# The negated identity moved behind the g tiles in a graph-attention and 30-step feed-forward kernel

## What was changed

The tile `neg_ident` (128 partitions x 512 bytes) is allocated behind `g_lo` and no longer behind `ident`. A tile of the same size, which nothing uses, takes its old place, so that all tiles up to `g_lo` keep their addresses. The three tiles behind it (`x_shift`, `c_less_1`, `rstd_g`) move by 512 bytes. In its new place the negated identity has the same remainder by 512 bytes as the g tiles. Instructions and their order stay as they are.

```diff
         ident = sb("ident", [P, P])
-        neg_ident = sb("neg_ident", [P, P], F32R)
+        spare_id = sb("spare_id", [P, P])
         avg = sb("avg", [P, P])
...
         g_hi = sb("g_hi", [P, GR, UT, CB, P], F32R)
         g_lo = sb("g_lo", [P, GR, UT, CB, P], F32R)
+        neg_ident = sb("neg_ident", [P, P], F32R)
         x_shift = sb("x_shift", [P, HALVES])
         c_less_1 = sb("c_less_1", [P, C])
         rstd_g = sb("rstd_g", [P, UNITS, UT])
```

## What the kernel has to compute

```python
# x: (64, 256, 256) f32, adj: (256, 256)
x = x + gnn(layernorm(x), adj, W, a)          # graph attention, 4 heads

def step(h, _):                                # 30 times
    h = h + 0.01 * jnp.tanh(h)
    h = h * jax.nn.sigmoid(h)
    h = _layernorm(h, ln_w, ln_b)
    h = jnp.einsum('bsc,dc->bsd', h, W) + b
    return (h, None)
x = x + scan(step, layernorm(x), None, length=30)
```

## Baseline

| | us |
|---|---|
| median of 3 runs | 4313.87 (4313.78 to 4315.97) |
| profiled execution, its own time | 4316.51 |
| its span | 4314.7 |
| PE busy | 4231.1 (98%) |
| DVE busy | 4206.0 (97%) |
| ACT busy | 3748.8 (87%) |
| POOL busy | 3396.3 (79%) |
| share of the chain that ended last | PE 95%, ACT 3%, issue 1%, DVE 1% |

### One profiled run, no edit

The page is one execution under the profiler, slowest core; times in us unless marked ns, Lnnn a source line. Parts: engine busy times, 40 slices in busy tenths (PEclk is TensorE's granted clock), DMA queues, the critical chain, the costliest instruction groups (busy, mean ns, idle before and its releaser), DMA issues.

```text
span 4314.7 us, 105817 instructions
## 1 busy us (share of the span) xinstructions
PE 4231.1 (98%) x36300; PEld 4153.1 (96%) x36300; DVE 4206.0 (97%) x8731; ACT 3748.8 (87%) x5698; POOL 3396.3 (79%) x2464
## 2 busy tenths in 40 slices
PE   7999997999999999999999999999999999999999
PEld 6898986999999999999999999999999999999999
DVE  7999996999999989999999999999999899999999
ACT  6999997888888898888888898888888988888887
POOL 1222217998888889988888889988888899888887
PEclk9999998999999999999999999999999999999999
DMA  2222222000000020000000020000000100000001
GB/s 63 83 80 83 83 73 93 0 0 0 0 0 0 0 78 0 0 0 0 0 0 0 10 68 0 0 0 0 0 0 0 39 0 0 0 0 0 0 0 39
DMA packets 87706, 85.54 MB, mean 20 GB/s; under 512 B 4720, under 2 KB 87536, under 8 KB 87664
## 3 DMA queue, kind: packets, MB, share of 16 engines
q1 hardware_dynamic: 87664, 85.08, 6.3%
HBM read 51.51 MB, written 33.55 MB: 20 GB/s over the span
## 4 chain that ended last, share of the span: by engine, by line
PE 95%; ACT 3%; issue 1%; DVE 1%; DMA 0%; SPq 0%; ACTq 0%; POOL 0%; DVEq 0%; POOLq 0%
PE ps L482 59%; PE ps L501 19%; PE ps L429 6%; PE ps L464 3%; PE ps L514 3%; PE ps L406 3%; PE ps L417 2%; ACT state L589 1%; ACT state L617 1%; PE ps L441 1%; PE ps L453 1%; ACT g_hi L612 1%; ACT g_lo L602 0%; DVE x_sb L702 0%; DMA lnb<-in_L_ffn_ln_b 0%
## 5 line engine op out<-in xcount | busy, mean ns | idle before, releaser
L357 POOL TENSOR_TENSOR state<-state,th 128x1024 f32<-128x1024 f32 x960 | 2291.3, 2410 | 54.6 <-ACT th L626 54.6
L482 PE MATMUL ps<-w_hi,g_hi 128*128 128x256 f32 x7680 | 2209.1, 288 | 0.0
L482 PE MATMUL ps<-w_lo,g_hi 128*128 128x256 f32 x7680 | 2127.1, 277 | 0.0
L482 PE MATMUL ps<-w_hi,g_lo 128*128 128x256 f32 x7680 | 2125.3, 277 | 0.0
L808 DVE SCALAR_TENSOR_TENSOR state<-ps,rstd,c_bc 128x256 f32<-128x256 f32 x3712 | 1539.8, 478 | 0.0
L482 PEld LDWEIGHTS ps<-w_lo,g_hi 128*128 128x128 f32 x7680 | 1446.1, 188 | 0.0
L482 PEld LDWEIGHTS ps<-w_hi,g_lo 128*128 128x128 f32 x7680 | 1444.4, 188 | 0.0
L482 PEld LDWEIGHTS ps<-w_hi,g_hi 128*128 128x128 f32 x7680 | 1444.2, 188 | 0.0
L612 ACT ACTIVATE g_hi<-ps 128x1024 fp32r<-128x1024 f32 x960 | 989.7, 1031 | 472.9 <-PE ps L501 472.8
L798 DVE BATCH_NORM_STATS2 st<-state 128x6 f32<-128x512 f32 x1920 | 1280.0, 713 | 15.2 <-ACT state L617 15.2
L501 PE MATMUL ps<-ident,state 128*128 128x128 f32 x7680 | 999.3, 273 | 39.8 <-ACT state L617 39.8
(11 more groups left out here) (80 smaller groups left out, 2535.7 us busy)
## 6 DMA issues: line engine op xcount, KB each, us to landing
xin<-in_x SPq DMA_DIRECT2D x64, 256.0 KB, 2.8
xres<-in_x SPq DMA_DIRECT2D x64, 256.0 KB, 2.7
x_scratch<-xres SPq DMA_DIRECT2D x64, 256.0 KB, 2.2
x_sb<-x_scratch SPq DMA_DIRECT2D x32, 512.0 KB, 8.7
out<-x_sb SPq DMA_DIRECT2D x32, 512.0 KB, 2.9
gw<-in_L_gnn_W SPq DMA_DIRECT2D x1, 256.0 KB, 2.6
a_bc<-in_L_gnn_a SPq DMA_DIRECT2D x1, 256.0 KB, 4.1
adj_i<-in_adj SPq DMA_DIRECT2D x1, 256.0 KB, 4.4
```

The source lines that it names most:

```text
L357: nc.gpsimd.tensor_tensor(state[:, j], state[:, j], th[:, j % TR], ALU.add).then_inc(f_u, 1)
L482: last = nc.tensor.matmul(ps[:, q + t // 2, t % 2 * C:(t % 2 + 1) * C], g[:, r, t, c], w[:, c], start=(c == 0 and n == 0), stop=(c == CB - ...
```

## Timing with the edit

The edit cost 0.69% of the run time.

The kernel with the change took 4350.47 us (median of 14 executions, 4325.80 to 4401.01) against 4313.68 us before (median of 14, 4313.31 to 4315.97): ratio 1.0069, 95% interval 1.0051 to 1.0086. The ratio also leaves out the one execution at 4401 us, which counts as a slow one by its length alone. The forecast was 4313 us with a range of 4304 to 4319 us.

The account below looks back on a forecast made before the run. The prediction took TensorE to bound the kernel where the change acts. A possible 6 to 10 us saving, partly taken back by VectorE, became 0 to -3 us, likeliest about -1 us: 4313 us, range 4304 to 4319 us.

Parts of the forecast that it names:

- The weight load: Load of the negated identity at its old address: 188 ns, exactly as from a g tile, so no visible cost.
- The saving if the address is the reason: At the 960 subtracting products: an excess of 6 to 10 ns each would go, 6 to 10 us in all.
- take back part of any gain: VectorE's next-state work, waiting for the products with almost no free time, would absorb some saving; no separate size given.
- The way to the other side: Subtracting product's two operands share a remainder by 512: 12 ns x 960 = 12 us more, 4326 us; chance of slower 0.13.
- 114 ns as the products' fixed pace: From a unit's second product to the subtracting one: 23 intervals in 2.62 us, 114 ns each, the base for the excess.
- TensorE bounds the kernel: Where the change acts, once the last stage runs: TensorE holds 95% of the chain of waits.

## Looking back

### Why the prediction was wrong

**The main cause.** The change gives the stationary operand of the subtracting product another byte address: its remainder by 512 goes from 128 to 448, that of g_hi, g_lo and state. With it TensorE's products g x w, 24 in each unit, can hold either of two paces, some 113.5 ns or 118 ns from one start to the next, through the 232 units of a batch of 240 that run without a wait; with the old remainder they hold only the quick one there. A slow batch, one at 118 ns, takes 24.6 us more than a quick one. The first measurement had 26 slow batches in 56, so 1 to 4 in each execution, and that is the 4350 us against 4314. The address was shown to be the cause by three single changes: the new place with remainder 128 took 4314.7 us and with 384 took 4313.9 us, both like the kernel before, while the old place with remainder 448 gave the same steps as the change, executions at 4301, 4327 and 4353 us, 24.6 us a slow batch. That the pace is a state handed on was shown by reading one subtracting product in eight from an operand with remainder 128: 4303.1 and 4303.3 us in two measurements, no slow batch in 20 executions.

**How the state passes on**, counted from the starts in the ten traces, at each subtracting product with no wait right before or behind it. From the quick pace to the slow one: never, in none of the kernels. From the slow pace, with the operand at remainder 128 or 384: to the quick one in 12 cases of 12. With remainder 448: it stayed slow in 939 cases and turned quick in 12. These 12 are not spread over the batches. TensorE waits only in the first units of a batch, at the edge to the one before. All 12 are the first such product behind the last of these waits, which 19 batches left slow: 12 turned quick and 7 stayed slow. Further on the slow pace outlived every product with remainder 448, 932 cases of 932. Behind a wait of TensorE the next unit was slow in 13 to 25 cases of 26, by trace (before: 25; the change: 23, 13 and 16). So with remainder 448 a batch's pace is open twice, at the last wait of its edge and at the first subtracting product behind it, and then holds to the end; what decides it there the runs do not show. With 128 or 384 that product made it quick every time.

**The weight load.** The prediction saw that the load from the old place takes 188 ns, as one from a g tile, and took this to mean that the old place costs nothing. The 188 ns were true and no sign of the cost: the load of the negated identity takes 188 ns at both paces. What changes is how the following products settle. Their distances, behind the long first one of 201 ns, are 122, 116, 114 and then 113 ns before; 116, 114 and 113 ns in a quick batch after; 118, 118, 118 ns and so on in a slow one. One kind of load does show the pace: that of g_hi for the product with w_lo takes 188 ns in a quick batch and 192 ns in a slow one. In the kernel with the change, in its slow first batch (720 to 1560 us), then in its quick fourth one (3600 to 4100 us):

```profile
L483 PEld LDWEIGHTS ps<-w_lo,g_hi 128*128 128x128 f32 x1755 | 337.0, 192 | 0.0
...
L515 PEld LDWEIGHTS ps<-g_hi,neg_ident 128*128 128x128 f32 x220 | 41.3, 188 | 0.0
```

```profile
L483 PEld LDWEIGHTS ps<-w_lo,g_hi 128*128 128x128 f32 x1074 | 202.2, 188 | 0.0
...
L515 PEld LDWEIGHTS ps<-g_hi,neg_ident 128*128 128x128 f32 x135 | 25.3, 188 | 0.0
```

**The saving if the address is the reason.** The prediction priced the excess of the subtracting product at 6 to 10 ns, 6 to 10 us in 960 units, and gave it little weight: its likeliest saving was 1 us. In quick batches the duration of that product fell by 4 ns, from 284 to 280, but a unit became (29.867 - 29.760) / 8 = 13 ns shorter, 9 of them in the distances between the 24 products and 2 to 3 behind the subtracting one. Over 960 units that is 13 us, and executions without a slow batch did take 4300 to 4304 us, below the range. So the old place did cost something, and mostly in the products behind the moved operand's own.

**VectorE.** The prediction had it take back part of any gain, as it is 97% busy. It did not. In the quick stretch it is busy for all of the 400 us and still keeps up:

```profile
1000.00:1400.00 400.00, 400.00 (x3453) 400.00 (x3452) 393.63 (x734) 343.16 (x419) 344.20 (x210) 1.00 0.00 0
1800.00:2200.00 400.00, 400.00 (x3551) 400.00 (x3551) 400.00 (x753) 345.91 (x432) 361.06 (x226) 1.00 0.00 0
```

The columns are PE, PEld, DVE, ACT and POOL; the first line is the slow batch, the second the quick one. In the slow batch VectorE has 6.4 us of idle time; in the quick one none. The mean distance from its statistics to the next state is 669 ns before, 658 ns in a quick batch and 761 ns in a slow one, so it had at least 10 ns a unit to give. Its busy share was no sign of a limit.

**The way to the other side.** The prediction's rival was that a remainder shared with the moving operand makes each subtracting product 12 ns longer, which gives 4326 us. It named a condition that fits the runs and the wrong place of the cost, and its 12 ns came from no row. The subtracting product is 288 ns instead of 284 in a slow batch, 4 ns. Of the (30.61 - 29.87) / 8 = 93 ns that a unit is longer, some 85 ns lie in the distances between the 24 products g x w. That 4326 us is one of the steps, the quick kernel plus one slow batch, is chance.

**The step that failed** is the treatment of 114 ns as the products' fixed pace, with only the moved operand's own product left to price. That TensorE bounds the kernel held: it has 95% of the chain after as before (a share of the whole span, and not of the last stage alone, as the prediction had it). But the 24 products, put at no change, are where the time went: 85 ns more a unit in a slow batch, 9 ns less in a quick one. Together with the rest of the unit this adds up to the measured average: the quick unit alone saves 13 us, and 26 slow batches in 14 executions are 1.9 x 24.6 = 46 us in each, so 33 us more, and 34 us were measured. In two later measurements of the same kernel 11 batches of 96 were slow, gain and cost all but cancelled, and the averages came to 4312 and 4314 us. That they agree with the forecast of 4313 us is luck: none of these 24 executions lay within its range of 4304 to 4319 us, they stood near 4301, 4327 and 4350 us.

The trace of before held the warning: its units at the batches' edges ran at 118 ns, 281 ns a product and not 277, and went back to 113.5 ns in a single unit. An instruction with two paces under the same clock asks what chooses between them, and a change of an operand's address may be the answer.

Two statements of the Trainium skill bear on this, both of the page "TensorE: Matmul & The Clock Gate". Its section "Back-to-back issue gap" says that in a stream of weight loads and products the spacing is set by both. The traces fit this and do not prove it: the address of one weight load's operand was changed, and under the same full clock the distance between products was 113.5 or 118 ns. Its section "Step-by-step: what each phase is for" says that weights and the streaming operand have SBUF read ports of their own, so that loading does not take read bandwidth from the running product. In these traces a change of one stationary operand's address alone moved the pace of the products by 4%, so the timing of the products is not independent of where a weight operand lies; whether a read port has to do with it no run shows.

**What stays open.** Why 26 of 56 batches were slow in the first measurement and 11 of 96 in two later ones of the same kernel; whether that is the chip or the occasion was not told apart. With the later share the change is neither faster nor slower (ratios 0.9998 and 0.9997, intervals from 0.9975 to 1.0020). Nor do the runs show the mechanism inside TensorE by which the address holds the pace. Nor do they show why 448 counts: g_hi, the product's moving operand, has it, and so have g_lo and state, the operands loaded right before and right after. It may also count for itself, as 448 lies 64 bytes off the grid of 128 bytes on which 128 and 384 lie; only these three remainders were measured, and one off the grid that no g tile has would tell.

### What to carry to other kernels

When TensorE bounds a kernel, look at the distance between its products batch by batch and unit by unit, not at the mean: 113.5 and 118 ns make 2.9% of a unit here (29.76 and 30.61 us for 8 units) and hide in a mean of 279 ns. If executions of one kernel stand on equally spaced levels, a stretch of the program has two paces; find its length from the spacing. When a small stationary operand is read between others, try its byte address as a setting of its own, and judge it by many executions: here remainders of 128 and 384 by 512 bytes were safe, and 448, that of the tiles around it, was not. Mixing was the best of what was measured: one product in eight with remainder 128, and the others with 448, kept all batches quick and made the kernel 0.23 to 0.25% faster than before.

### What was not expected of the hardware

- TensorE keeps a pace of 118 ns or of 113.5 ns between products with the same operands, the same instructions and a granted clock of 1.00, over 232 units in a row and more. One stationary operand's byte address decides whether the slower pace can last.
- The state passes through 8 transposes, which run at 109 ns in both cases.
- The weight load of g_hi for the product with w_lo takes 188 ns at the quick pace and 192 ns at the slow one; those of the other products keep 188 ns.
- A wait of TensorE often leaves the products at 118 ns (behind 13 to 25 waits of 26, by trace), and one product with a remainder of 128 or 384 bytes ended that in 12 cases of 12. One with a remainder of 448 ended it in 12 of 19 where it was the first behind the waits, and in none of 932 later ones.
